# Two gated cross-attention layers with a routed feed-forward: reordering the work in and behind the routing stage

## The chip, the cores and the metric

The kernel runs on one core of a Trainium2 chip. The metric is the device time of one execution in microseconds (us).

## The reference, cut to what matters

Four sequences of 1024 rows with 256 features go through two layers. Layer 0 is a cross-attention over 64 keys, then a feed-forward whose heavy half is applied only to rows that a router picks. Layer 1 is a second cross-attention, then a gate layer that keeps the 32 largest of 256 softmax scores in two branches.

```
x = x + tanh(g_xattn[0]) * xattn0(layernorm(x), ctx)
x = x + tanh(g_ffn[0])   * ffn0(layernorm(x))
x = x + tanh(g_xattn[1]) * xattn1(layernorm(x), ctx)
x = x + tanh(g_ffn[1])   * ffn1(layernorm(x))

ffn0(x):
    light = gelu(rms_norm(x) @ w1_light + b1_light) @ w2_light + b2_light      # every row, hidden 128
    s = x @ routing_token                                                      # [4, 1024]
    50 times: a = const - eps * logsumexp((s + b) / eps);  b = -relu(s + a)
    score, idx = top_k(exp((s + a + b) / eps), 256)                            # 256 rows of each sequence
    heavy = gelu(rms_norm(x[idx]) @ w1_heavy + b1_heavy) @ w2_heavy + b2_heavy # hidden 1024
    return light + scatter(heavy * gate(score), idx)
```

Only the part from the end of the first attention to the start of the second is changed: light half, routing, heavy half, and the first steps of the second attention.

## The kernel before, in words

The five engines run hand-written instruction streams (one function each, under `@block.tensor`, `@block.scalar`, `@block.vector`, `@block.gpsimd`, `@block.sync`), tied together by semaphores. An engine works strictly in the order that is written, so a wait holds up everything behind it on the same engine. The rows of x stay in SBUF as 32 tiles of 128 rows. A chunk is four tiles (512 rows, eight chunks), a batch is one sequence (eight tiles).

The stretch in question, in its order of time:

- Keys and values of the second attention: PE projects them (L1389, L1400), ACT copies the keys out, DVE computes the low part of the keys (`keys_low`) and, in `values`, adds the value bias and masks the values (L1298, L1300), all of it ahead of `route()`.
- Routing, `route()`: PE lays the logits out (`lay_out`, L1585), then spreads the logits of each batch to rows (`spread_logits`, L1654), which ACT copies out (`save_rows`). DVE iterates in four blocks of 12, 12, 12 and 14 iterations (`route_iteration`). Between two blocks ACT computes a logarithm (`relevel`) and a new set of exponentials (`lane_exp`).
- Beside the iterations run two other things. Ranks: 32 compares of 1024 columns (16 on GpSimd, L459, 16 on DVE, L1067) fill four buffers, and PE counts each (`count_above`, L1626, eight small products); a buffer is written again when its compare has been counted. Light half: for each of eight chunks PE transposes the rows (L1596), ACT copies them out (L739), PE multiplies (L1604), ACT applies gelu (L741). ACT does two chunks in each block, between a load of the gelu table (L753) and a load of the logarithm and exponential table (L756).
- Selection: some 20 small DVE operations in a chain (L1111 to L1162) turn level and ranks into a slot for each picked row. GpSimd at that time clears two buffers (L463) and builds the masked keys `k16` (`keys16`, L402).
- Light half out: PE multiplies each chunk by the second light weight (`light_out`, L1616), DVE adds it to x (`light_to_x`, L1074), two tiles at a time. Before that DVE builds the key pairs (L964).
- Heavy half: GpSimd scatters the rows of 32 tiles to DRAM (L473, one indirect DMA a tile), SP loads the 256 picked rows of a batch, PE transposes and multiplies (L1683, L1695, L1706), ACT applies gelu (L769), DVE scales (`save_heavy`), SP stores, GpSimd gathers back (L480), DVE adds to x (`add_heavy`, L1170), for the last batch GpSimd itself (L496). GpSimd also clears the gather buffer between two batches.
- Second attention: before a chunk can be projected, DVE takes statistics of its rows (`row_stats_of`), GpSimd makes the scale (`row_rstd`), ACT normalises (`normalize`, L639), PE transposes (`transpose_h`, L1411), ACT copies (`evac_hT`), PE projects the queries (L1417). From then on PE, ACT and DVE repeat one step per chunk.

## Time and profile before

| what | value |
|---|---|
| median of 3 runs | 736.81 us (735.18 to 737.52) |
| profiled execution, its own time | 736.02 us |
| span of its trace | 734.2 us |
| busy PE, DVE, ACT, POOL | 571.0, 518.3, 373.6, 452.5 us |

The span runs from the first to the last instruction; the 1.8 us between it and the execution's own time lie around it. The busy times are sums over stages of quite different kinds, so no one of them is the bound of the whole.

### The profile page before, as it was taken

The page shows a single profiled execution, that of the slowest core. Times are in us where ns is not written, and L with a number is a line of the kernel's source. Part 1 is how long each engine was busy: PE and PEld are TensorE (multiplying, and loading weights), DVE is VectorE, ACT ScalarE, POOL GpSimd, SP SyncE. Part 2 cuts the span into 40 slices and gives each one's busy share as a digit, 9 for nine tenths or more (in the row PEclk, how much of TensorE's full clock was granted, in tenths as well). Part 3 has the DMA queues.
Part 4 walks back from the last instruction along what each step waited for, and adds up shares of the span by engine and source line. Part 5 has one row for each costly group of instructions (what it writes and reads, how often), then busy time and mean ns, then how long its engine had stood idle before and what let it go on. Part 6 is the DMA issues. An engine that isn't in the chain of part 4 may idle for free.

```text
span 734.2 us, 11600 instructions
## 1 busy us (share of the span) xinstructions
PE 571.0 (78%) x3151; PEld 328.6 (45%) x3151; DVE 518.3 (71%) x1742; ACT 373.6 (51%) x811; POOL 452.5 (62%) x540
## 2 busy tenths in 40 slices
PE   4779999985866549996876999999856777677764
PEld 3325455543643336885523545444423434334432
DVE  2768887756768875132361767764569999999997
ACT  2647677632434400322345777757575555555553
POOL 2805555634777777757472565643247878888875
PEclk9989999999978859998997999999989999999996
DMA  8800000000000001211000000000000010010011
GB/s 287 319 1 1 1 1 1 1 8 1 2 1 0 1 4 42 69 46 31 27 15 1 1 0 1 1 1 2 1 0 1 0 35 24 0 58 0 21 37 57
DMA packets 15825, 20.27 MB, mean 28 GB/s; under 512 B 2296, under 2 KB 14108, under 8 KB 15520
## 3 DMA queue, kind: packets, MB, share of 16 engines
q1 hardware_dynamic: 11688, 16.20, 6.5%
q0 software_dynamic: 3072, 2.13, 1.0%
q10 hardware_dynamic: 1016, 1.33, 0.5%
q8 instruction: 26, 0.43, 0.2%
q14 instruction: 23, 0.19, 0.1%
HBM read 16.47 MB, written 9.45 MB: 35 GB/s over the span
## 4 chain that ended last, share of the span: by engine, by line
PE 42%; DVE 36%; issue 9%; ACT 6%; POOL 5%; DMA 1%; DVEq 0%; SPq 0%; ACTq 0%; POOLq 0%
DVE arena L1247 13%; DVE arena L1242 11%; PE bank L1417 6%; PE bank L1494 5%; PE bank L1478 4%; PE bank L1483 3%; PE bank L1460 3%; POOL big L480 3%; PE bank L1616 2%; PE bank L1604 2%; PE bank L1411 2%; DVE max L921 2%; PE bank L1706 2%; PE bank L1695 2%; PE bank L1430 1%
## 5 line engine op out<-in xcount | busy, mean ns | idle before, releaser
L921 DVE TENSOR_REDUCE max<-bank 128x8 bf16<-128x512 f32 x128 | 79.0, 679 | 0.8 <-PE bank L1430 0.8
L1247 DVE MATCH_REPLACE8 arena<-arena 128x256 f32<-128x256 f32 x192 | 76.2, 400 | 0.0
L1242 DVE MAX8 arena<-arena 128x8 f32<-128x256 f32 x192 | 70.5, 404 | 0.0
L1417 PE MATMUL bank<-arena,kvqo 128*128 128x512 f32 x128 | 63.1, 618 | 2.9 <-ACT arena L648 1.9
L1494 PE MATMUL bank<-kvqo,arena 128*128 128x256 f32 x256 | 61.8, 386 | 1.7 <-DVE arena L932 1.7
L639 ACT ACTIVATE arena<-x,shift,rstd 128x256 f32 (+1 forms) x64 | 33.2, 589 | 53.2 <-POOL shift L395 53.1
L459 POOL TENSOR_SCALAR arena<-big,logit 128x1024 bf16<-128x1024 f32 x16 | 45.2, 2842 | 18.4 <-PE bank L1626 15.7
L833 ACT ACTIVATE arena<-arena,minus_top 128x256 f32<-128x256 f32 x64 | 29.0, 500 | 53.4 <-DVE arena L1247 53.4
L1783 PE MATMUL bank<-gate_all,arena 128*128 128x256 f32 x128 | 43.3, 469 | 15.1 <-ACT arena L826 15.1
L532 POOL TENSOR_TENSOR arena<-arena 128x512 f32<-128x512 f32 x31 | 39.3, 1268 | 22.4 <-ACT arena L833 22.4
L1494 PEld LDWEIGHTS bank<-kvqo,arena 128*128 128x128 f32 x256 | 47.1, 190 | 11.6 <-issue 5.6
L932 DVE TENSOR_TENSOR arena<-bank,arena 128x512 f32<-128x512 f32 x32 | 22.1, 691 | 37.9 <-ACT arena L680 35.9
L1430 PE MATMUL bank<-arena 128*128 128x512 bf16 x128 | 39.3, 388 | 12.3 <-DVE max L921 8.8
L769 ACT ACTIVATE arena<-bank,consts 128x256 f32<-128x256 f32 x32 | 14.8, 471 | 59.1 <-PE bank L1695 59.1
L1769 PE MATMUL bank<-gate_all,big 128*128 128x512 f32 x64 | 39.3, 701 | 6.9 <-ACT arena L820 4.4
L938 DVE TENSOR_TENSOR x<-x,bank 128x512 f32<-128x512 f32 (+1 forms) x32 | 21.8, 682 | 26.5 <-PE bank L1494 26.5
L473 POOL DMA_INDIRECT rows_in<-normed,slot x32 | 31.5, 984 | 13.9 <-issue 9.1
L480 POOL DMA_INDIRECT big<-rows_out,slot x32 | 32.3, 1010 | 10.9 <-issue 9.4
L678 ACT ACTIVATE arena<-bank 128x512 f32<-128x512 f32 x32 | 19.4, 605 | 36.3 <-PE bank L1478 36.3
L449 POOL TENSOR_TENSOR x<-x,out_bias 128x1024 f32<-128x1024 f32 x16 | 37.7, 2360 | 0.2
L390 POOL TENSOR_SCALAR var_eps<-mean_var 128x4 f32<-128x4 f32 x16 | 3.8, 235 | 54.5 <-DVE mean_var L912 54.1
L1417 PEld LDWEIGHTS bank<-arena,kvqo 128*128 128x128 f32 x128 | 22.1, 191 | 33.6 <-issue 28.5
(251 smaller groups left out, 1530.7 us busy)
## 6 DMA issues: line engine op xcount, KB each, us to landing
x<-in_x SPq DMA_DIRECT2D x1, 3072.0 KB, 22.6
out<-x SPq DMA_DIRECT2D x3, 1024.0 KB, 4.4
heavy_w<-in_heavy_w SPq DMA_DIRECT2D x1, 2048.0 KB, 11.4
arena<-rows_in SPq DMA_DIRECT2D x4, 257.0 KB, 2.8
x<-in_x SPq DMA_DIRECT2D x2, 512.0 KB, 9.5
kvqo<-in_kvqo SPq DMA_DIRECT2D x2, 512.0 KB, 9.2
kvqo<-in_kvqo SPq DMA_DIRECT2D x1, 1024.0 KB, 13.4
rows_out<-arena SPq DMA_DIRECT2D x4, 256.0 KB, 2.2
```

Of the source, the lines that this page charges most:

```text
L449: pool.tensor_tensor(rows, rows, out_bias[:, :].unsqueeze(1).to_broadcast([P, CHUNK_TILES, DIM]), ALU.add).then_inc(s["biased"], 1)
L459: pool.tensor_scalar(larger16[k % 4], logit_rows[:, k // 8, :], logit[:, k:k + 1], None, ALU.is_lt).then_inc(compared[0], 1)
L480: pool.indirect_dma_start(heavy_rows[b % 2][:, t - 8 * b, :], None, rows_out[b], bass.IndirectOffsetOnAxis(ap=slot[:, t:t + 1], axis=0), b ...
L532: pool.tensor_tensor(taken, expw[e], taken, ALU.subtract).then_inc(G["taken_ready"], 1)
L921: dve.tensor_reduce(max16[:, t, :, 2 * m:2 * m + 2], quad[j % 4][:, :].rearrange("p (i r k) -> p i r k", i=4, r=2), AX_X, ALU.max).then_in ...
L1242: dve.max(top8[:, r, br, :], source).then_inc(top_step, 1)
L1247: dve.match_replace(work[e][:, cols], top8[:, r, br, :], source, FOUND).then_inc(top_step, 1)
L1417: mm = pe.matmul(front[m][:, :], Wq[l][:, k, m * P:(m + 1) * P], hT[:, k, :], start=(k == 0), stop=(k == KH - 1))
L1430: mm = pe.matmul(quad[j % 4][:, :], q16[:, m, t * P:(t + 1) * P], k16[:, ds(b, 1), m, :, :].rearrange("p a h k -> p (a h k)"), start=True, ...
L1494: mm = pe.matmul(out, yT[:, m, t * P:(t + 1) * P], Wo[l][:, m, :], start=(i == 0 and m == 0), stop=(i == 1 and m == KH - 1), skip_group_ch ...
L1769: pe.matmul(mid[e][:, :], groups[t // 4][:, t % 4 * P:(t % 4 + 1) * P], lin_bd[:, :], start=True, stop=False)
L1783: mm = pe.matmul(out_banks[e][:, 0:DIM], sparseT[:, k, :], gate_w[:, k, :], start=(k == 0), stop=(k == KH - 1))
```

## The change

What it does, part by part:

1. Values of the second attention: the bias goes into the product as one more small product on PE (row `BV` of `bias3`), and ACT copies the halves out (`values1`) instead of DVE's add and mask. DVE's `keys_low` moves into `route()`, behind the first exponentials' arguments.
2. Routing: ACT takes chunk 0, then 1 and 2, then 3 and 4, then 5, 6, 7 in the four blocks. It stores the light hidden values without gelu (`light_held`), and applies all eight gelus in place behind the last exponential. The table loads in the blocks are gone.
3. Compares: five of each batch's eight go to GpSimd, three to DVE, with rings of six and of four buffers. PE counts eight compares in a fixed order (`COUNT_ORDER`) behind every second chunk.
4. GpSimd has no clears and no `keys16` any more: DVE clears (`clear`) and builds the keys between the light additions. DVE's light additions come ahead of key pairs and gate weights.
5. GpSimd behind the scatter: the bias of the output is scaled first, then gathers with `row_rstd` between them: batch 0, half of batch 1, scale 1, other half, scale 2, batch 2, scale 3, batch 3. DVE adds the last heavy batch, behind the first two chunks of the attention.
6. Start of the second attention: the first transposes, their copy, and the second normalisation move into the last heavy batch. Statistics of chunks 1 and 2 move ahead of the heavy part's last steps.

The diff, cut to its core:

```diff
+        COUNT_ORDER = [(0, 0), (1, 0), (0, 1), (1, 1), (0, 2), (0, 3), (1, 2), (0, 4)]
+        POOL_TILES, DVE_TILES = 5, 3
+        counted_after = {(who, n * (DVE_TILES if who else POOL_TILES) + i): 8 * n + at0 + 1
+                         for n in range(BATCH) for at0, (who, i) in enumerate(COUNT_ORDER)}
...
             def route_rows():
-                for k in range(0, TILES, 2):
-                    if k % 8 == 0:
-                        pool.wait_ge(rows_sb, 2 * (k // 8) + 2)
-                    if k >= 4:
-                        pool.wait_ge(counted, k - 3)
-                    pool.tensor_scalar(larger16[k % 4], logit_rows[:, k // 8, :], logit[:, k:k + 1], None,
+                for q in range(BATCH * POOL_TILES):
+                    n, i = divmod(q, POOL_TILES)
+                    if i == 0:
+                        pool.wait_ge(rows_sb, 2 * n + 2)
+                    if q >= 6:
+                        pool.wait_ge(counted, counted_after[0, q - 6])
+                    pool.tensor_scalar(larger16[0][q % 6], logit_rows[:, n, :], logit[:, 8 * n + i:8 * n + i + 1], None,
                                        ALU.is_lt).then_inc(compared[0], 1)
-                for i in range(2):
-                    clear(i)
-                step.settle()
-                keys16(S[1], range(BATCH))
                 pool.wait_ge(slot_ready, 1)
...
+                gate_out_bias(1)
                 pool.wait_ge(light_added, 2 * CHUNKS)
-                for b in range(BATCH - 1):
-                    gather(b)
-                    if b == 1:
-                        row_rstd(S[1], 1)
-                    if b < 2:
-                        pool.wait_ge(mixed, b + 1)
-                        clear(b)
-                        step.settle()
+                gather(0)
+                gather(1, range(4))
+                row_rstd(S[1], 1)
+                gather(1, range(4, 8))
                 row_rstd(S[1], 2)
-                gather(BATCH - 1)
-                pool.wait_ge(gathered[BATCH - 1], 16 * 8)
-                pool.tensor_tensor(x[:, TILES - 8:, :], x[:, TILES - 8:, :], heavy_rows[1][:, :, :], ALU.add).then_inc(mixed, 1)
+                gather(2)
+                row_rstd(S[1], 3)
+                gather(3)
...
# ACT
-                    act.activation(light_gT[n], mid[0][:, :], ACT.Gelu, bias=ffn0_cols[:, 4:5]).then_inc(light_g, 1)
+                    step.did(act.activation(light_gT[n], mid[0][:, :], ACT.Identity, bias=ffn0_cols[:, 4:5]))
+                    step.settle()
+                    act.sem_inc(light_held, 1)
...
+                def values1():
+                    for b in range(BATCH):
+                        act.wait_ge(S[1]["v_ps"], b + 1)
+                        for r in range(2):
+                            half = slice(64 * r, 64 * r + 64)
+                            heads = lambda ap: ap.rearrange("p (h r d) -> p h r d", r=2, d=HEAD_DIM)[half, :, r, :]
+                            ins = act.activation(heads(v_all[:, b, :]), heads(mid[b % 2][:, 0:DIM]), ACT.Copy)
+                        ins.then_inc(S[1]["v_sb"], 1)
-                save_rows(0)
+                values1()
                 lane_exp(0)
-                for n in range(len(ROUTE_BLOCKS)):
-                    act.preload_act_table_set("gelu_and_others")
-                    for i in range(2):
-                        light_chunk(2 * n + i)
-                    act.preload_act_table_set("natural_log_exp_and_others")
+                for n, chunks in enumerate(((0,), (1, 2), (3, 4), (5, 6, 7))):
+                    for i in chunks:
+                        light_chunk(i)
                     relevel(n)
...
                 act.preload_act_table_set("gelu_and_others")
+                for n in range(CHUNKS):
+                    act.activation(light_gT[n], light_gT[n], ACT.Gelu).then_inc(light_g, 1)
...
                 heavy(BATCH - 1)
+                act.wait_ge(picked_read, 1)
+                evac_hT(S[1], 0)
+                normalize(S[1], 4, 1)
...
# DVE, route()
                 exp_args()
+                keys_low(S[1], 1)
...
-                        if j % 3 == 0 and j < 12:
-                            compare(2 * n + j // 6, 1 if j % 6 == 0 else 3)
+                        if j in (2, 5, 8):
+                            compare(n, j // 3)
...
# DVE, behind route()
+                    for n in range(CHUNKS):
+                        for g in range(2):
+                            light_to_x(n, g)
+                        if n % 2 == 1:
+                            keys16(s, n // 2)
+                    copy_picked(0)
+                    gate_picked(0)
+                    for i in range(2):
+                        dve.memset(heavy_rows[i][:, :, :], 0.0).then_inc(cleared, 1)
                     key_pairs(s)
...
-                    for n in range(CHUNKS):
-                        for g in range(2):
-                            light_to_x(n, g)
...
                     row_stats_of(s, 0, 0, step)
+                    clear(0)
                     copy_picked(3)
                     save_heavy(2)
                     gate_picked(3)
+                    dve.sem_inc(picked_read, 1)
+                    row_stats_of(s, 4, 1, step)
                     add_heavy(1)
+                    dve.wait_ge(mixed, 2)
+                    row_stats_of(s, 8, 2, step)
+                    clear(1)
                     save_heavy(3)
                     add_heavy(2)
...
                 chunk_pair(0, True, True)
                 if l == 0:
                     gate_ffn0()
+                else:
+                    add_heavy(BATCH - 1)
...
# PE
+                    if l == 1:
+                        mm = pe.matmul(mid[b % 2][:, 0:DIM], ones16[:, :], bias3[:, BV, :], start=False, stop=True)
...
-                for n in range(CHUNKS):
-                    light_hidden(n)
+                for n in range(BATCH):
+                    light_hidden(2 * n)
+                    light_hidden(2 * n + 1)
+                    for who, i in COUNT_ORDER:
+                        count_above(n, who, i)
...
                     if b + 1 < BATCH:
                         transpose_picked(b + 1)
+                    else:
+                        pe.wait_ge(S[1]["k_low"], KH)
+                        transpose_h(S[1], 0)
                     pe.wait_ge(heavy_done, b + FIRST)
```

## Rows read from the trace of the kernel before

**Rows 1.** Second iteration block: us; PE, PEld, DVE, ACT, POOL busy; clock; DMA; GB/s

```profile
211.60:227.50 15.90, 10.24 (x88) 6.61 (x88) 12.96 (x67) 6.07 (x10) 10.81 (x5) 0.71 0.00 1
```

**Rows 2.** Timeline of the routing's start: start, us, engine, line, operation [idle before]

```profile
183.85 1.99 PE L1400 MATMUL bank<-kvqo,ctx_all 128*128 128x256 f32 x8 [2.70 <-DVE arena L1300]
187.26 0.27 PE L1585 MATMUL bank<-lanes_in,consts 128*32 128x32 f32 x8 [1.42 <-DVE lanes_in L1079]
190.30 0.25 DVE L1054 TENSOR_SCALAR_CACHE_REDUCE lane_capped<-lane_exps 128x32 f32<-128x32 f32 x1 [1.15 <-ACT lane_exps L732]
191.07 0.83 DVE L1067 TENSOR_SCALAR arena<-big,logit 128x1024 bf16<-128x1024 f32 x1
```

**Rows 3.** Groups from 177 to 270 us: count, busy us, mean ns, idle before

```profile
L459 POOL TENSOR_SCALAR arena<-big,logit 128x1024 bf16<-128x1024 f32 x16 | 45.2, 2842 | 18.4 <-PE bank L1626 15.7 <-ACT big L728 2.8
L1067 DVE TENSOR_SCALAR arena<-big,logit 128x1024 bf16<-128x1024 f32 x16 | 15.1, 941 | 1.9 <-PE bank L1626 1.4
L1626 PE MATMUL bank<-ones,arena 128*128 128x1 bf16 x256 | 9.8, 165 | 15.7 <-DVE arena L1067 15.7
L753 ACT ACT_TABLE_LOAD x4 | 5.1, 1283 | 0.1
```

**Rows 4.** Timeline of the second block of iterations

```profile
210.88 0.23 ACT L732 ACTIVATE lane_exps<-lane_args 128x33 f32<-128x33 f32 x1 [2.54 <-DVE lane_args L1049]
...
213.56 3.78 PE L1604 MATMUL bank<-arena,light_w 128*128 128x512 f32 x4
...
217.61 1.95 PE L1596 MATMUL bank<-consts,normed 128*128 128x128 f32 x8
...
220.73 1.98 PE L1604 MATMUL bank<-arena,light_w 128*128 128x512 f32 x4 [0.78 <-ACT arena L739]
...
227.26 0.23 ACT L732 ACTIVATE lane_exps<-lane_args 128x33 f32<-128x33 f32 x1 [2.31 <-DVE lane_args L1049]
```

**Rows 5.** Timeline of the selection

```profile
256.67 9.85 POOL L402 TENSOR_TENSOR arena<-arena,consts 128x512 bf16<-128x512 f32 x8
257.33 0.16 DVE L1111 TENSOR_SCALAR minus_a<-bank 128x4 f32<-128x4 f32 x1 [0.48 <-PE bank L1669]
...
258.06 1.17 DVE L1116 TENSOR_SCALAR args<-args 128x32 f32<-128x32 f32 x1
...
265.38 1.18 DVE L1135 CAST flag<-arena 128x32 bf16<-128x32 f32 x1
```

**Rows 6.** Timeline from the light additions to the third heavy batch

```profile
268.75 1.20 PE L1616 MATMUL bank<-light_w,arena 128*128 128x256 f32 x2
...
270.95 1.25 POOL L473 DMA_INDIRECT rows_in<-normed,slot  x1 [4.44 <-DVEq L1164]
...
289.44 0.69 DVE L1074 TENSOR_TENSOR x<-x,bank 128x512 f32<-128x512 f32 x1 [0.40 <-PE bank L1617]
...
306.27 7.07 PE L1695 MATMUL bank<-arena,heavy_w 128*128 128x256 f32 x32
...
312.19 1.06 POOL L480 DMA_INDIRECT big<-rows_out,slot  x1 [0.31 <-issue]
...
320.74 7.07 PE L1695 MATMUL bank<-arena,heavy_w 128*128 128x256 f32 x32
...
324.43 2.29 DVE L1170 TENSOR_TENSOR x<-x,big 128x2048 f32<-128x2048 f32 x1 [1.65 <-DMA big<-rows_out,slot]
```

**Rows 7.** Timeline of the last heavy batch and the attention's first chunk

```profile
343.37 2.07 ACT L639 ACTIVATE arena<-x,shift,rstd 128x256 f32<-128x256 f32 x4 [15.05 <-POOL shift L395]
...
345.86 5.42 PE L1695 MATMUL bank<-arena,heavy_w 128*128 128x256 f32 x16 [7.02 <-ACT arena L769]
...
392.38 1.97 PE L1411 MATMUL bank<-consts,arena 128*128 128x128 f32 x8 [8.04 <-ACT arena L639]
```

**Rows 8.** The chain that ended last: the next two transposes of that kind

```profile
411.51 1.04 PE bank L1411 x8
...
428.74 1.04 PE bank L1411 x8
```

131 lines of the change are left out of this document (67 added, 64 removed).

## Prediction

> **What bounds the kernel now.** I went through the chain of waits first, then took its stretches from 183 to 412 us one by one in the timeline. Outside them the change edits nothing but loads and bias rows. Inside, a different thing ends last in each stage, so shares of busy time say little.
>
> At the start of routing PE has two value batches to go and sits idle for 2.70 us until DVE has masked the earlier ones; the logits are laid out at 187.26 and the first iteration starts at 190.30 [rows 2]. In an iteration block no engine is full: DVE is busy 12.96 of 15.90 us, and TensorE's granted clock is 0.71, between its levels of 1.2 and 2.4 GHz [rows 1]. The block's order shows why: exponentials, then a product of 3.78 us (PE had been idle), transposes, a second product of 1.98 us (full clock), a log, exponentials again, 16.4 us in all [rows 4]. So ACT and PE with the light chunks set the length, and ACT loads two tables in it [rows 3]. In the selection DVE alone is the path, and operations on 32 columns take 1.17 us while GpSimd builds keys [rows 5]. The light half is PE's pace (DVE waits 0.40 for each), the heavy half too, at 14.47 us a batch [rows 6]. Two holes follow: PE waits 7.02 us in the last heavy batch, behind an ACT normalisation that itself waited for GpSimd's scale, and 8.04 us in the attention's first chunk, for the same kind of scale [rows 7].
>
> **The change part by part.** Times are of the profiled execution (736.02 us); "lead" is how much earlier than before a point is reached.
>
> *Start of routing.* PE was free at 183.85 - 2.70 = 181.15 and the last two batches take 1.99 [rows 2]. Eight passes in 1.99 make 0.25 each; the bias is one more pass a batch at bf16, between 0 and 0.25, and I take 0.1, so 0.4. ACT's two half copies a batch are about 0.3 each (33 columns cost 0.23 [rows 4], 256 columns 0.52 [rows 7]), less than PE needs for a batch, so they hide under PE. Layout at 183.5, lead 3.7 (bounds 2.9 to 4.1). The moved key remainder on DVE falls into its wait for the exponentials (1.15 [rows 2]); if that cover went it would cost under 1. First iteration at about 186.5.
>
> *Iteration blocks.* An iteration takes 0.77 (190.30 to 191.07 [rows 2]) and a DVE compare 0.94 on average [rows 3]. DVE alone needs 12 x 0.77 + 3 x 0.94 = 12.1. From the second product's end (222.71) to the next exponentials is 4.55 [rows 4]; without one table load (1.28 [rows 3]) and the last store (some 0.7) the turn is 2.6. So DVE by itself makes 14.7 a block. ACT and PE: the old 16.38, less two loads (2.57), plus six more groups of counts between the two chunks. 256 counts take 9.8 us [rows 3], so 48 cost 1.8: 15.6. I take 15.6, since the engines alternate as in [rows 4].
>
> Exponentials then come at 186.5 + 14.7 = 201.2 (the first block has one chunk, DVE sets it), 216.8 and 232.4. The last block holds three chunks: 13.0 for two and 4.4 for the third (copies 1.1, product 1.98, store 0.7, rest of the transposes 0.6). The third product ends at 249.1, 64 counts take 2.5, and the level is on DVE at 252.0 instead of 257.33 [rows 5]. Lead 5.3.
>
> GpSimd's compares are the other candidate: 20 x 2.84 = 56.8 [rows 3] from about 187.1. PE counts some 5.3 us after a block's exponentials, so the ring of six holds compares 7, 12 and 17 for 2.4, 1.4 and 1.4, and the last compare ends at 249.1, level with PE. Nothing is to spare there: each further microsecond on either lands on the path. Bounds: 14.7 a block gives lead 8.8; the second product also at 3.78 in every block gives -1.9.
>
> *Selection.* Five operations, 258.06 to 265.38, take about 1.0 more than the 0.16 of a small one without a GpSimd instruction beside it [rows 5]. With GpSimd waiting for the slots, 4.9 come back (bounds 3 to 5). ACT's eight gelus need a load and some 0.6 each, about 6.3, under a chain of some 7.5, and PE's first product needs only the first of them. Lead 10.2.
>
> *Light half.* Sixteen steps of 0.69 + 0.40 = 1.09, of which the first two run at half clock (1.20 for two products at the start, so 2.1 a step): 19.5, where 20.7 were spent [rows 6]. That 1.1 was the wait behind key pairs, now returned. But eight key operations, 0.69 each by the addition of the same size, come in four pairs between the additions; 1.38 against 0.40 of slack stalls PE 1.0 in each of three, 3.0 together (bounds 0 to 4). The fourth pair holds the first copy of picked rows, 0.7. Lead 10.2 + 1.1 - 3.0 - 0.7 = 7.6. Clears and key pairs follow that copy with nearly nine microseconds until the next one, so they are free.
>
> *Heavy half.* Scatters run at 1.29 each ((312.19 - 270.95) / 32 [rows 6]), from about 260.7 to 302. Batch 0's product ends at 298.7, scaled and stored by about 302 (an estimate, level with the scatters' end), so gather 0 runs to 312.3 and its addition (2.29) and statistics are done by 319. Half of gather 1 waits for its store (316.5), ends at 321.7, the scale at 323.6, ACT's normalisation at 325.7. Batch 3's products start at 327.6: the 7.02 hole closes with 1.9 to spare, and the second half is back from 5.42 to 3.54. Less 0.5 for the longer transposes: +8.4, lead 16.0.
>
> *Restart.* Transposes and copy ahead of the projection (2.3) leave the path. What is late next is the addition of batch 2, which DVE now has ahead of the first maxima: second scale at 333, eight gathers to 343.3, landed 345.3, added 347.6. That takes 1.1 back. Lead 17.2. The third scale is ready at 345, ahead of its use, so 8.04 goes, and the slow step after it (19.13 from 392.38 to 411.51, against 17.23 for the next [rows 7, 8]) gives 1.9. The addition of the last batch on DVE costs 2.29 less some 0.9 of slack, and the statistics moved ahead of the second chunk's maxima give back as much. Lead 27.1.
>
> Sum: 736.0 - 27.1 = 709. The profiled execution lies 0.8 under the median of the runs shown, which changes nothing here. Shifts under 0.3%, some 2 us, can't be told from no change.
>
> **A rule against it.** DVE's sixteen compares have a mean of 0.94, with GpSimd at its own compares of 2.84 for 45.2 us of the same 65; the first took 0.83 [rows 2, 3]. The Trainium skill, "SBUF — State Buffer", section "Who interferes with whom", says that a DVE operation in a two-port mode and a GpSimd operation exclude each other for a whole instruction. The trace bears it out only in part, since no mean near 2 is seen; by it the sum would be 719, the second rival's.
>
> **The rivals.**
>
> 1. *Routing gains nothing.* Count, ring and light chunks hold each other up, the second products run at 3.78 too, lead -1.9 instead of 5.3: 716. For it: PE idles longer in a block with one engine chain. Against: transposes ahead of the second product keep PE at work, and it ran at 1.98 [rows 4]. 14%.
> 2. *DVE's compares wait out GpSimd's.* GpSimd compares nearly without a break now. If each waits for half of one (1.42) on top of the 0.83 of the first, it costs 2.25 instead of 0.94, and three make a DVE block of 14.7 + 3.9 = 18.6: 3.0 more than forecast in each of three blocks, and 1 in the last, 719. Against: the mean of 0.94 [rows 3]. 6%.
> 3. *A hole stays.* The last heavy batch has 1.9 to spare. If the scale comes late, ACT is held as before, and up to 8.4 returns: 717. Or the third scale is late by as much. 9%.
> 4. *More than forecast.* Blocks at DVE's 14.7, keys hidden under PE's pace: 700. 10%.
> 5. *Slower than before.* GpSimd's DMA queue becomes the bound: DVE clears and builds keys beside its scatters now, and everything to the restart goes through 48 of them in a row. From 260.7 they end at 333 with their waits; the result is worse than before only when the second scale comes 27 later, at 360. That needs (360 - 260.7 - 3) / 48 = 2.0 each instead of 1.29; at 2.2 the time is 746. Against: the 1.29 were measured beside DVE's sixteen additions. 4%.
>
> Forecast, 702 to 714: 55%. That DVE, ACT and GpSimd each save nothing together (within 0.3% of before): 2%.
>
> **How the numbers follow.** 709 is the forecast's time. Low 699 takes in rival 4, high 720 rivals 1 to 3 with part of their spread; about two in ten stay outside, in mixed and worse cases. Faster 0.94, same 0.02, slower 0.04: all cases but the fifth, and the one of no change, end under 734.
>
> **What would show it.** Right: layout near 183.5; no table load among the iterations; blocks of 15 to 16 us between exponentials; the five slow operations of the selection near 0.2; no ACT wait in the last heavy batch; the first chunk's transposes without a wait of 8. Wrong: GpSimd's last compare after 252, a DVE wait of several microseconds on counts, or additions of batch 2 later than 350.

## The result, and the profile after

The changed kernel takes 717.49 us (median of four runs, 717.26 to 718.41), the kernel before 737.16 beside it: a ratio of 0.974, 95% interval 0.972 to 0.976, so faster, by 19.7 us. The forecast was 709, in a range of 699 to 720. The profiled execution is one of 718.41 us with a span of 716.6. Up to the end of the heavy part it keeps the forecast's times within a microsecond (lead 15.2 there, from 358.24 to 343.06, for 16.0); most of the 8.5 us that are missing are missing behind it.

Timeline of the changed kernel, routing and selection (start, us, engine, line, operation, idle before), the answer to [rows 2, 4, 5]:

```profile
184.49 0.27 PE L1620 MATMUL bank<-lanes_in,consts 128*32 128x32 f32 x8
186.68 0.23 ACT L730 ACTIVATE lane_exps<-lane_args 128x33 f32<-128x33 f32 x1 [1.52 <-DVE lane_args L1064]
201.21 0.23 ACT L730 ACTIVATE lane_exps<-lane_args 128x33 f32<-128x33 f32 x1 [2.40 <-DVE lane_args L1064]
210.92 3.78 PE L1641 MATMUL bank<-arena,light_w 128*128 128x512 f32 x4 [1.18 <-ACT arena L737]
216.85 0.23 ACT L730 ACTIVATE lane_exps<-lane_args 128x33 f32<-128x33 f32 x1 [1.10 <-DVE lane_args L1064]
231.83 0.23 ACT L730 ACTIVATE lane_exps<-lane_args 128x33 f32<-128x33 f32 x1 [2.06 <-DVE lane_args L1064]
237.16 11.30 POOL L467 TENSOR_SCALAR arena<-big,logit 128x1024 bf16<-128x1024 f32 x4 [1.12 <-PE bank L1661]
237.38 1.43 DVE L1083 TENSOR_SCALAR arena<-big,logit 128x1024 bf16<-128x1024 f32 x1
250.78 0.15 DVE L1118 TENSOR_SCALAR lane_log<-lane_log 128x1 f32<-128x1 f32 x1 [5.29 <-ACT lane_log L746]
251.93 0.16 DVE L1128 TENSOR_SCALAR minus_a<-bank 128x4 f32<-128x4 f32 x1 [0.48 <-PE bank L1709]
252.35 0.18 DVE L1133 TENSOR_SCALAR args<-args 128x32 f32<-128x32 f32 x1
260.20 1.25 POOL L472 DMA_INDIRECT rows_in<-normed,slot  x1 [11.74 <-DVEq L1181]
```

The blocks between the exponentials take 14.53, 15.64 and 14.98 us (14.7, 15.6 and 15.6 were forecast), with no table load among them. The second light product of the second block (L1641, 210.92) takes 3.78 us, where the forecast had 1.98; the window over this block (the same columns as in [rows 1]) has a granted clock of 0.57:

```profile
201.00:217.00 16.00, 12.23 (x88) 7.15 (x88) 11.66 (x69) 4.02 (x10) 15.16 (x6) 0.57 0.00 0
```

DVE waits 5.29 us for the last logarithm: the light chunks, not its iterations, set the last block. The level stands at 251.93 (forecast 252.0), and the selection's slow operations of [rows 5] are at 0.18.

The heavy part, the answer to [rows 6, 7]:

```profile
282.93 8.86 PE L1735 MATMUL bank<-arena,heavy_w 128*128 128x256 f32 x32 [1.18 <-DVE arena L1200]
325.67 2.07 ACT L637 ACTIVATE arena<-x,shift,rstd 128x256 f32<-128x256 f32 x4 [4.42 <-POOL shift L402]
328.14 7.07 PE L1735 MATMUL bank<-arena,heavy_w 128*128 128x256 f32 x32
```

The hole of 7 us in the last heavy batch is gone: the normalisation ends at 327.74 and the products start at 328.14 without a wait. The first batch takes 8.86 where the kernel before took 7.17 and the later batches take 7.07, at a granted clock of 0.81 over 283 to 292 us, a mean between TensorE's levels of 1.2 and 2.4 GHz.

And the restart of the attention, where it goes wrong (GpSimd, DVE and PE together):

```profile
333.05 2.10 POOL L398 TENSOR_SCALAR minus_mean<-mean_var 128x4 f32<-128x4 f32 x1
348.96 2.29 DVE L1187 TENSOR_TENSOR x<-x,big 128x2048 f32<-128x2048 f32 x1 [4.83 <-DMA big<-rows_out,slot]
352.49 2.48 DVE L935 TENSOR_REDUCE max<-bank 128x8 bf16<-128x512 f32 x4
352.72 1.94 PE L1446 MATMUL bank<-consts,arena 128*128 128x128 f32 x8 [4.46 <-DVE q_low L958]
361.80 4.66 POOL L456 TENSOR_TENSOR x<-x,out_bias 128x1024 f32<-128x1024 f32 x2
363.23 3.52 DVE L1388 TENSOR_SCALAR kvqo<-kvqo,gates 128x512 f32<-128x512 f32 x1
367.49 2.38 PE L1465 MATMUL bank<-arena 128*128 128x512 bf16 x4 [2.35 <-DVE max L935]
397.33 2.37 POOL L559 TENSOR_TENSOR x<-x,bias 128x1024 f32<-128x1024 f32 x1
397.99 3.87 DVE L1187 TENSOR_TENSOR x<-x,big 128x2048 f32<-128x2048 f32 x1
```

Three things stand there. The addition of batch 2 (L1187, 348.96) is later than forecast, and everything that restarts the attention is queued behind it on DVE. The scale of the output weights (L1388) takes 3.52 us; it takes 0.47 in E8 below. It starts inside two GpSimd additions of the output bias (L456, 361.80 to 366.46) and ends just behind them, and the second chunk's maxima are queued behind it. The last batch's addition takes 3.87; batch 2's, of the same form, took 2.29. The chain of waits gives the steps that follow, the answer to [rows 8] (start, us, what):

```profile
372.89 1.04 PE bank L1446 x8
...
390.00 1.02 PE bank L1446 x8
...
410.81 1.04 PE bank L1446 x8
```

Steps of 17.1 and 20.8: the second should have been 17.2 as well. From there on both kernels keep 17.2 a step, and the gate layer is unchanged, so the lead that the last of these three rows has against the last of [rows 8], 17.9 us, is the result.

Windows of the same stretch (us; PE, PEld, DVE, ACT, POOL busy; granted clock; DMA; GB/s):

```profile
350.00:360.00 10.00, 7.28 (x22) 4.19 (x23) 7.45 (x11) 3.10 (x5) 8.00 (x8) 0.66 0.09 20
360.00:365.00 5.00, 3.79 (x23) 1.26 (x21) 3.19 (x3) 4.73 (x10) 4.67 (x4) 1.00 0.08 18
365.00:372.00 7.00, 4.61 (x17) 1.01 (x20) 6.53 (x9) 1.67 (x5) 1.45 (x1) 0.53 0.00 0
```

Over and behind PE's wait of 4.46 us the clock is down to a mean of 0.66, around the wait for the scale to 0.53: each stall is paid a second time in slower products (the eight transposes at 352.72 take 1.94, the same eight in E3, behind a wait of 0.63, take 1.07).

### The profile page after: what moved, and what is told of

Read it like the earlier page. It is cut to its first block, busy times and chain, and to the rows that moved or that the text cites. A ratio compares the mean times of both kernels' runs of the same rounds, so it can differ in the third digit from the quotient of the medians.

```text
span 716.6 us, 11616 instructions
## 1 busy us (share of the span) xinstructions
PE 581.0 (81%) x3155; PEld 331.3 (46%) x3155; DVE 523.8 (73%) x1743; ACT 369.9 (52%) x819; POOL 449.3 (63%) x531
## 4 chain that ended last, share of the span: by engine, by line
PE 46%; DVE 36%; issue 7%; ACT 6%; POOL 2%; DMA 2%; DVEq 0%; ACTq 0%; SPq 0%; POOLq 0%
DVE arena L1269 13%; DVE arena L1264 12%; PE bank L1452 6%; PE bank L1529 5%; PE bank L1513 5%; PE bank L1518 4%; PE bank L1641 3%; PE bank L1735 3%; PE bank L1749 3%; PE bank L1495 3%; PE bank L1446 2%; PE bank L1465 2%; DVE max L935 2%; PE bank L1651 2%; DMA kvqo<-in_kvqo 1%
## 5 line engine op out<-in xcount | busy, mean ns | idle before, releaser
L1269 DVE MATCH_REPLACE8 arena<-arena 128x256 f32<-128x256 f32 x192 | 78.1, 420 | 0.0
L1264 DVE MAX8 arena<-arena 128x8 f32<-128x256 f32 x192 | 72.5, 424 | 0.0
L467 POOL TENSOR_SCALAR arena<-big,logit 128x1024 bf16<-128x1024 f32 x20 | 57.7, 2902 | 2.8 <-PE bank L1661 2.6
L1826 PE MATMUL bank<-gate_all,arena 128*128 128x256 f32 x128 | 44.8, 482 | 15.1 <-ACT arena L840 15.1
L1465 PE MATMUL bank<-arena 128*128 128x512 bf16 x128 | 41.5, 404 | 15.0 <-DVE max L935 11.4
L472 POOL DMA_INDIRECT rows_in<-normed,slot x32 | 34.0, 1062 | 21.2 <-DVEq L1181 11.7
L779 ACT ACTIVATE arena<-bank,consts 128x256 f32<-128x256 f32 x32 | 15.2, 474 | 55.6 <-PE bank L1735 55.6
L1641 PE MATMUL bank<-arena,light_w 128*128 128x512 f32 x32 | 26.0, 958 | 15.7 <-ACT arena L737 15.7
L1826 PEld LDWEIGHTS bank<-gate_all,arena 128*128 128x128 f32 x128 | 26.1, 226 | 26.2 <-ACT arena L840 23.2
```

Of the source, the lines that this page charges most:

```text
L467: pool.tensor_scalar(larger16[0][q % 6], logit_rows[:, n, :], logit[:, 8 * n + i:8 * n + i + 1], None, ALU.is_lt).then_inc(compared[0], 1)
L1264: dve.max(top8[:, r, br, :], source).then_inc(top_step, 1)
L1269: dve.match_replace(work[e][:, cols], top8[:, r, br, :], source, FOUND).then_inc(top_step, 1)
L1465: mm = pe.matmul(quad[j % 4][:, :], q16[:, m, t * P:(t + 1) * P], k16[:, ds(b, 1), m, :, :].rearrange("p a h k -> p (a h k)"), start=True, ...
L1641: mm = pe.matmul(mid[0][:, :], w1l[:, k, :], hT[:, k, :], start=(k == 0), stop=(k == KH - 1))
L1826: mm = pe.matmul(out_banks[e][:, 0:DIM], sparseT[:, k, :], gate_w[:, k, :], start=(k == 0), stop=(k == KH - 1))
```

## The experiments

All times are medians, with the kernel before at 736.3 to 736.7 beside the experiments and at 737.2 beside the changed kernel; brackets behind a time hold its ratio to the kernel before and that ratio's 95% interval. Steps are read from the timeline of one execution each: from the first heavy product to the second transposes of the attention's rows (PE L1446, "restart"), and on to the third, fourth and fifth, which the text calls the steps to the first, second and third chunk (0, 1 and 2 in the table).

| kernel | us | heavy to restart | to chunk 0 | to chunk 1 | to chunk 2 |
|---|---|---|---|---|---|
| before | 737.2 | 76.02 | 24.67 | 19.07 | 17.22 |
| changed | 717.5 | 69.79 | 20.10 | 17.11 | 20.82 |
| E1 scale early | 710.4 | 69.01 | 14.48 | 17.11 | 20.02 |
| E2 last addition on GpSimd | 717.8 | 69.90 | 24.02 | 17.10 | 17.24 |
| E3 addition of batch 2 later | 705.3 | 65.96 | 14.05 | 17.10 | 20.01 |
| E4 all three | 703.7 | 65.96 | 14.06 | 17.10 | 17.22 |
| E7 routing alone | 727.9 | 76.53 | 24.60 | 19.35 | 17.23 |
| E8 GpSimd waits for the scale | 711.7 | 69.86 | 15.79 | 17.10 | 21.27 |
| E10 E1 and E2 | 707.9 | 69.03 | 14.41 | 17.10 | 17.24 |
| E9 E4, keys moved | 700.1 | 66.46 | 14.05 | 17.11 | 17.23 |
| E11 one operand on GpSimd | 715.0 | 69.76 | 17.51 | 17.09 | 20.02 |

**E1, the scale early.** The line is moved, nothing else:

```diff
                     dve.tensor_scalar(bias1[:, :], bias1[:, :], gates[:, 3:4], None, ALU.mult).then_inc(gate_ready, 1)
+                    dve.wait_ge(attn_w_in[l], 16)
+                    dve.tensor_scalar(Wo[l][:, :, :], Wo[l][:, :, :], gates[:, 2 * l:2 * l + 1], None, ALU.mult).then_inc(wo_ready, 1)
...
-                dve.wait_ge(attn_w_in[l], 16)
-                dve.tensor_scalar(Wo[l][:, :, :], Wo[l][:, :, :], gates[:, 2 * l:2 * l + 1], None, ALU.mult).then_inc(wo_ready, 1)
+                if l == 0:
+                    dve.wait_ge(attn_w_in[l], 16)
+                    dve.tensor_scalar(Wo[l][:, :, :], Wo[l][:, :, :], gates[:, 2 * l:2 * l + 1], None, ALU.mult).then_inc(wo_ready, 1)
```

> The changed kernel with one line moved: VectorE scales the second layer's output weights right behind the gate layer's bias, in the stretch of the heavy products, instead of behind the second chunk's queries. The changed kernel took 717.5 us. Theory A (VectorE standing behind GpSimd's additions of the output bias set the first chunk's end): the 3.52 us that this instruction took there leave the path, the second chunk's maxima start at about 363.3 to 363.9 instead of 366.7, and the time is 714.2 to 714.9. Rival B (GpSimd's late queue or the last batch's gathered rows set the loop's start, and the scale only filled a hole): the later chunks keep their times, and the time is 717 to 718.

710.42 us (ratio to before 0.965, 0.962 to 0.967). Theory A holds and is too small: the step to the first chunk falls by 5.62, not by some 3. The scale's own 3.5 are gone, and the clock, 0.53 in the changed kernel's window 365 to 372, is 1.00 from 355 on. The other 2.1 go with the clock; no run takes the two apart.

**E2, the last batch's addition on GpSimd.**

```diff
                 for c in range(2):
                     add_out_bias(s, c)
+                if l == 1:
+                    pool.wait_ge(mixed, BATCH - 1)
+                    pool.wait_ge(gathered[BATCH - 1], 16 * 8)
+                    pool.tensor_tensor(x[:, TILES - 8:, :], x[:, TILES - 8:, :], heavy_rows[1][:, :, :], ALU.add).then_inc(mixed, 1)
...
-                else:
-                    add_heavy(BATCH - 1)
```

> The changed kernel with the last batch's addition given back to GpSimd, behind its two additions of the output bias; VectorE's addition between the chunk pairs is gone. Theory A (that addition stood on the path between the second and the third chunk): the step from the second chunk's transposes to the third's falls from 20.8 us to the steady 17.2, and the time is 713.5 to 714.5. Rival B (what is late there is GpSimd, whose reciprocal roots for the third chunk come behind its normalised rows and the bias of the gate layer): the step stays at 20 to 21 us, or GpSimd's extra 4.7 us come back in the first chunk, and the time is 717 to 720.

717.77 us: both theories have half of it. The step to the third chunk falls by 3.58, as A has it, and the step to the first grows by 3.92, as B allowed. This is the experiment's timeline at that place:

```profile
362.21 4.66 POOL L456 TENSOR_TENSOR x<-x,out_bias 128x1024 f32<-128x1024 f32 x2
363.67 7.93 DVE L1392 TENSOR_SCALAR kvqo<-kvqo,gates 128x512 f32<-128x512 f32 x1
366.82 4.49 POOL L578 TENSOR_TENSOR x<-x,big 128x2048 f32<-128x2048 f32 x1
372.35 1.18 PE L1467 MATMUL bank<-arena 128*128 128x512 bf16 x2 [6.76 <-DVE max L939]
```

The unplanned find: with one GpSimd addition more in the row, the same scale takes 7.93 us instead of 3.52, and it ends 0.29 behind the last addition (366.82 + 4.49 = 371.31). Here it waits for the whole row of them. In the profiles of E5 and E6, where it began 0.3 us behind the start of the first of two, it took 4.68 and 4.69.

**E3, the addition of batch 2 behind the first maxima.**

```diff
                     save_heavy(3)
-                    add_heavy(2)
...
                 for j in range(8):
                     row_max(s, 0, j)
+                if l == 1:
+                    add_heavy(2)
```

> The changed kernel with the third batch's addition moved on VectorE from before the first queries to behind the first chunk's eight maxima. Theory A (the addition waits 4.83 us for the gathered rows and holds the maxima, and they hold the loop): the first maximum starts at about 348.7 instead of 352.5, the time falls by 3.7 from that alone, and by up to 2.9 more because the output weights' scale then falls before GpSimd's additions of the bias: 710.9 to 713.8. Rival B (the wait only moves: the first exponentials wait for the same addition, and GpSimd's last gathers still end at 362): the time is 716.5 to 718.

705.25 us (0.955, 0.953 to 0.958), better than A's best. The restart comes 3.83 earlier, as A has it, and the next step falls by 6.05:

```profile
352.54 2.28 DVE L1187 TENSOR_TENSOR x<-x,big 128x2048 f32<-128x2048 f32 x1
353.14 2.54 POOL L480 DMA_INDIRECT big<-rows_out,slot  x1 [0.30 <-issue]
356.85 0.48 DVE L1389 TENSOR_SCALAR kvqo<-kvqo,gates 128x512 f32<-128x512 f32 x1
360.91 4.69 POOL L456 TENSOR_TENSOR x<-x,out_bias 128x1024 f32<-128x1024 f32 x2
```

The scale now comes 4 us ahead of GpSimd's additions and takes 0.48. So E3 moves two things at once: the addition out of the restart, and the scale out of GpSimd's additions.

**E4, the three together.** The edits of E1, E2 and E3.

> The three moves together: the output weights' scale early, the third batch's addition behind the first maxima, the last batch's addition on GpSimd. Theory A, with each of the three losses on one path and in a row: 3.7 + 2.9 + 3.6 = 10.2 us below the changed kernel, 707.3, in a range of 705.5 to 709.5; that would give back what the forecast of 709 missed. Rival B (one later bound, GpSimd's queue behind its last gathers, stands behind all three): 713 to 717.

703.69 us (0.953, 0.951 to 0.956), 13.8 under the changed kernel where 10.2 were expected. The window over the restart shows what was not in that sum:

```profile
347.00:357.00 10.00, 7.79 (x42) 3.45 (x41) 8.98 (x13) 6.52 (x11) 7.53 (x8) 1.00 0.08 18
```

Without the stalls the clock stays at its upper level. The losses are not independent either: E3 alone takes away what E1 takes away, because it moves the scale out of the way, so only E2's 2.8 us come on top of it in the third step (20.01 to 17.22), and of those 1.6 show in the medians.

**E5, GpSimd busy in the selection.** Zeros and 16-bit keys go back to GpSimd, behind the last count; DVE's are taken out.

```diff
+                pool.wait_ge(counted, TILES)
+                for i in range(2):
+                    pool.memset(heavy_rows[i][:, :, :], 0.0).then_inc(cleared, 1)
+                keys16(S[1], range(BATCH))
                 pool.wait_ge(slot_ready, 1)
...
-                        if n % 2 == 1:
-                            keys16(s, n // 2)
                     copy_picked(0)
                     gate_picked(0)
-                    for i in range(2):
-                        dve.memset(heavy_rows[i][:, :, :], 0.0).then_inc(cleared, 1)
                     key_pairs(s)
```

> The changed kernel with one part undone: GpSimd again writes the zeros of the gathered rows and makes the 16-bit keys, from the last count on, so beside VectorE's selection; VectorE has neither the key pairs between the light additions nor the two memsets. Theory A (GpSimd's two-input work holds VectorE's small instructions in the selection, as the forecast priced it): the slots come 4.9 us later than in the changed kernel, the three stalls of TensorE of 0.5 us between the light products go, the first heavy product starts 3.4 us later, and the time is 719.5 to 722.5. Rival B (the small instructions are slow in the kernel before for another reason): slots as in the changed kernel, the first heavy product 1.5 us earlier, 715 to 717.5.

720.61 us, as A has it in the sum. The selection's rows:

```profile
252.67 1.63 DVE L1142 TENSOR_SCALAR arena<-args 128x32 f32<-128x32 f32 x1
254.23 9.82 POOL L409 TENSOR_TENSOR arena<-arena,consts 128x512 bf16<-128x512 f32 x8
254.35 1.19 DVE L1147 SCALAR_TENSOR_TENSOR arena<-arena 128x32 f32<-128x32 f32 x1
255.58 0.19 DVE L1149 TENSOR_REDUCE part_sum<-arena 128x4 f32<-128x32 f32 x1
264.13 0.18 DVE L1170 CAST flag<-arena 128x32 bf16<-128x32 f32 x1
266.81 1.25 POOL L476 DMA_INDIRECT rows_in<-normed,slot  x1 [2.76 <-DVEq L1185]
287.39 7.17 PE L1735 MATMUL bank<-arena,heavy_w 128*128 128x256 f32 x32 [0.78 <-DVE arena L1204]
```

Operations that took 0.17 to 0.19 in the changed kernel take 0.9 to 1.6; a reduction of one operand (0.19) is untouched, and so is the cast behind the last key (0.18). The first scatter comes at 266.81 instead of 260.20, 6.6 later, more than the 4.9 of the forecast, since here the zeros stand in the selection as well. From the level on, the first scatter comes 15.6 us later here, 8.3 in the changed kernel and 13.6 in the kernel before. Each slow operation ends just behind the GpSimd instruction that runs: the one at 254.35 ends at 255.54, behind the first of eight key instructions of 1.25 us that follow one another to 264.05. The first heavy product starts 4.5 later, but its batch then runs in 7.17 us instead of 8.86.

**E6, gelu back in the blocks**, with a table load on either side of the light chunks of a block.

```diff
-                    step.did(act.activation(light_gT[n], mid[0][:, :], ACT.Identity, bias=ffn0_cols[:, 4:5]))
+                    step.did(act.activation(light_gT[n], mid[0][:, :], ACT.Gelu, bias=ffn0_cols[:, 4:5]))
...
+                    act.preload_act_table_set("gelu_and_others")
                     for i in chunks:
                         light_chunk(i)
+                    act.preload_act_table_set("natural_log_exp_and_others")
                     relevel(n)
...
-                for n in range(CHUNKS):
-                    act.activation(light_gT[n], light_gT[n], ACT.Gelu).then_inc(light_g, 1)
+                act.sem_inc(light_g, CHUNKS)
```

> The changed kernel with gelu back in the four blocks of iterations, with its table loads (one before the light chunks of a block, one behind them); the pass of gelu behind the blocks is gone. Theory A (ScalarE's and TensorE's chain of the light chunks sets the blocks, VectorE waits for the logarithm): two loads of 1.28 us more in each block, 2.56 x 4 less the 0.5 that the first block has free, so the levels come 9.8 us later and the time is 726 to 728.5. Rival B (VectorE's iterations set the blocks and the loads fall into ScalarE's waits for TensorE): 0 to 3 us more, 717.5 to 720.5.

722.80 us (single runs from 718.5 to 727.0), between the theories in the time. The blocks decide for A:

```profile
186.70 0.23 ACT L730 ACTIVATE lane_exps<-lane_args 128x33 f32<-128x33 f32 x1 [1.52 <-DVE lane_args L1065]
204.05 0.23 ACT L730 ACTIVATE lane_exps<-lane_args 128x33 f32<-128x33 f32 x1 [2.13 <-DVE lane_args L1065]
222.16 0.23 ACT L730 ACTIVATE lane_exps<-lane_args 128x33 f32<-128x33 f32 x1 [1.99 <-DVE lane_args L1065]
239.93 0.23 ACT L730 ACTIVATE lane_exps<-lane_args 128x33 f32<-128x33 f32 x1 [1.85 <-DVE lane_args L1065]
```

17.35, 18.11 and 17.77: 2.82, 2.47 and 2.79 more than in the changed kernel, about two loads each. The first heavy product starts 10.0 later (292.90). Of that, 1.7 come back in the first heavy batch (7.17 again); the span is 8.6 longer in the profiled execution, the median 5.3. The profiled run is the slowest of the four, at a mean granted clock of 0.916; the fastest, 718.5, ran at 0.929. Why the clock differs between them is not settled.

**E7, routing alone**: gathers, zeros, scales and the last addition in the order of before behind the heavy part.

> The changed kernel with its order behind the heavy part undone: gathers, zeros, reciprocal roots and the last addition stand on GpSimd as in the kernel before, the first chunk's transposes and the second's normalised rows behind the heavy part as before. What is left of the change is the routing. Theory A (two separate gains that add up): the lead of 8.8 us at the first heavy product stays to the end, 737.0 - 8.8 = 728.2, in a range of 726.5 to 730; the order behind the heavy part is then worth 10 to 12 us of the whole 19.5. Rival B (behind the heavy part the kernel waits for GpSimd's gathers, which have a length of their own from the scatters on, so that an earlier start is worth less): 731 to 737.

727.92 us (0.988, 0.987 to 0.990): A. The steps behind the first heavy product are those of before within 0.6. So what comes ahead of the heavy products is worth 8.5 and the order behind the heavy part 10.4.

**E8, GpSimd waits for the scale.**

```diff
+                if l == 1:
+                    pool.wait_ge(wo_ready, 2)
                 for c in range(2):
                     add_out_bias(s, c)
```

> The changed kernel with one wait more: GpSimd's two additions of the second layer's output bias wait until VectorE has scaled the output weights; the order on every engine is unchanged. Theory A (the 3.52 us of that scale are GpSimd's addition held against it): the scale takes 0.5 to 0.6 us, the second chunk's maxima start about 2.9 us earlier, and the time falls as far as it did with the scale moved early, to 709.5 to 712. Rival B (the scale is slow for another reason, the last gathers' writes, say): it takes 3 us or more again, and the time is 717 to 721.

711.71 us: A. DVE's order is unchanged, and only the GpSimd additions are held back:

```profile
360.88 0.47 DVE L1390 TENSOR_SCALAR kvqo<-kvqo,gates 128x512 f32<-128x512 f32 x1
361.36 3.08 DVE L937 TENSOR_REDUCE max<-bank 128x8 bf16<-128x512 f32 x5
361.44 4.67 POOL L456 TENSOR_TENSOR x<-x,out_bias 128x1024 f32<-128x1024 f32 x2 [2.05 <-DVE kvqo L1390]
```

0.47 instead of 3.52, for one wait of 2.05 us on an engine that nobody is waiting for. With E2, this makes the cause shown and not only argued. The maxima, which read banks, keep their pace beside the same additions (five in 3.08). Of the 5.8 us in the median the four steps of this execution show 3.8; it also reached the first heavy product 2.43 earlier (280.50), and ahead of that the edit changes nothing, so that part is spread between executions.

**E9, the keys behind the light half**, on top of E4.

```diff
-                        if n % 2 == 1:
-                            keys16(s, n // 2)
                     copy_picked(0)
                     gate_picked(0)
+                    for b in range(BATCH):
+                        keys16(s, b)
+                    key_pairs(s)
+                    dve.wait_ge(s["k16_ready"], BATCH * KH)
+                    dve.wait_ge(s["k_pairs"], 4)
+                    copy_picked(1)
                     for i in range(2):
                         dve.memset(heavy_rows[i][:, :, :], 0.0).then_inc(cleared, 1)
-                    key_pairs(s)
...
-                    dve.wait_ge(s["k16_ready"], BATCH * KH)
-                    dve.wait_ge(s["k_pairs"], 4)
-                    copy_picked(1)
```

> The kernel with the three moves together (703.7 us), and VectorE's eight instructions for the 16-bit keys moved from between the light additions to behind the first picked rows' copy, its two memsets and the scaling of the gate layer's weights behind the second copy. Theory A (the keys stall TensorE's light products three times by 0.5 us and hold the first copy by another 0.4): the first heavy product starts 1.9 us earlier, and the time is 701.8; if that also keeps the clock up through the first heavy batch, as in the run with the keys on GpSimd (7.17 us for its first products where the others have 8.86), 700.1. Rival B (the keys now hold the second copy, and the second batch's products wait for it): 703 to 705.

700.14 us (0.950, 0.947 to 0.952), the lowest median of all, 36 under the kernel before beside it and 17 under the changed one. Against E4 it is not clear of noise: the single runs overlap (696.3 to 702.6, and 697.6 to 704.7).

```profile
278.23 7.17 PE L1741 MATMUL bank<-arena,heavy_w 128*128 128x256 f32 x32 [0.78 <-DVE arena L1204]
...
278.92 4.91 DVE L1326 TENSOR_TENSOR arena<-arena,consts 128x512 bf16<-128x512 f32 x8
```

From the first exponentials to the first heavy product it is 93.85 us (184.38 to 278.23), in E4 95.36 (186.38 to 281.74): 1.5, not the 1.9 expected. The first batch runs in 7.17 as A's second half has it; in this execution a later heavy batch is slower instead (the step to the restart is 66.46, not 65.96 less 1.7), and the routing began 2.0 earlier than in E4, though ahead of it the edit changes nothing. What the move of the keys is seen to give is 1.5, not the whole 3.6 between the medians.

**E10, E1 and E2 together.**

> The changed kernel with two of the three moves: the output weights' scale early and the last batch's addition on GpSimd; the third batch's addition stays ahead of the first maxima. Theory A (with the addition on GpSimd alone nothing was gained only because the scale stood against one addition more): the two gains now add up, the step from the second to the third chunk is 17.2 us, and the time is 710.4 less 2.8 to 3.6, 706.8 to 707.6. Rival B (GpSimd's longer queue in the first chunk costs the loop's start by itself): 709.5 to 713.

707.91 us, 0.3 above A's range and 1.6 under B's; the steps are A's. With the scale out of the way GpSimd's third addition costs nothing, and E2's edit, worth nothing alone, is worth 2.5.

**E11, one operand on GpSimd**, for the second layer's first two chunks.

```diff
                 for c in range(2):
-                    add_out_bias(s, c)
+                    if l == 0:
+                        add_out_bias(s, c)
+                    else:
+                        pool.wait_ge(s["h_ready"], c + 1)
+                        rows = x[:, c * 4:c * 4 + 4, :].rearrange("p a d -> p (a d)")
+                        pool.tensor_scalar(rows, rows, 1.0, None, ALU.mult).then_inc(s["biased"], 1)
```

> The changed kernel with GpSimd's two additions of the output bias for the second layer's first two chunks replaced by a product with the constant 1.0, the same rows in and out but one operand instead of two; those two chunks' output bias is left out. Theory A (what holds VectorE's scale of the output weights is GpSimd's second operand: the compares in routing, with one operand, held VectorE's compares little): the scale takes 0.5 to 0.8 us and the first chunk comes as early as with the scale moved, 709.5 to 712. Rival B (any GpSimd instruction of this length holds it): the scale takes 2 to 5 us again and the time is 716 to 720.

715.01 us (two runs), neither theory:

```profile
360.92 5.72 POOL L579 TENSOR_SCALAR x<-x 128x1024 f32<-128x1024 f32 x2
362.42 1.59 DVE L1393 TENSOR_SCALAR kvqo<-kvqo,gates 128x512 f32<-128x512 f32 x1
```

The scale takes 1.59 and ends at 364.01, just behind the first of the two products (half of 5.72: 363.8). It waits for the one that runs, not for the row. So the second operand is not all of the cause: one operand held the scale too. That it decides whether DVE gets in between two GpSimd instructions is not shown either, for in E5 small DVE instructions got in between key instructions that have two operands.

## Why the prediction was right, and where it was not

**Start of routing: right.** The layout is at 184.49, not 183.5, but this execution's first attention ended 1.25 later (PE L1424 at 178.78, before 177.53). The bias pass costs the 0.1 that was taken: it is 0.27 long, but the next product starts 0.1 behind its start (181.37, 181.47).

**Iteration blocks: right in the sum, not in its terms.** The blocks took 14.5, 15.6 and 15.0, and the level stands at 251.93 for 252.0. E6 shows that ScalarE's and TensorE's chain of the light chunks sets them: two table loads put into that chain make a block 2.5 to 2.8 longer. But the forecast let the second product of a block run at 1.98 as in [rows 4], and it ran at 3.78, 3.56 and 3.78 (210.92, 225.16, 241.54), the first of them with a granted clock of 0.57 over its block. In the second block that is 1.8 too little, and the sum came out because the way from that product's end to the next exponentials was 2.15 (214.70 to 216.85), where 4.55 less a table load makes 3.27, and the counts added 1.3 instead of 1.8. That is luck: rival 1's sign was there, and only its price was not.

Rival 2, from the Trainium skill's rule that a DVE operation in a two-port mode and a GpSimd operation exclude each other ("SBUF — State Buffer", section "Who interferes with whom"), did not come in this stage: DVE's twelve compares have a mean of 0.89 (nine of them 0.75) beside GpSimd's twenty of 2.90. The trace says more than a mean, though. A DVE compare of the changed kernel that began within 0.9 us of the start of a GpSimd compare ended its wait 0.91 behind that start (at 237.38, 0.22 behind 237.16, it took 1.43), and one that began later ran in 0.75.

**Selection: right in its cause and size.** The slow ones took 0.18 instead of about 1.2, and the way from the level to the first scatter is 5.35 shorter than before, for 4.9. E5 prices it at 6.6 with the zeros in it. One reading was wrong: the 0.16 at 257.33 in [rows 5] is not without GpSimd beside it, since the keys run from 256.67. It reads a bank; its like in E5 took 0.16 beside the zeros as well.

**Light half: a term too large.** The key pairs were forecast to stall PE 1.0 in each of three places; they stall it 0.48, 0.48 and 0.52. The lead at the first heavy product is 8.76 (forecast 7.6). E9 gives back 1.5 of them.

**Heavy half: right but for the clock.** The hole in the last batch closed, with 0.4 to spare and not 1.9, since the first scale was ready at 325.63 instead of 323.6. The first batch at 8.86, where the kernel before had 7.17, was not in the sum.

**Restart: the step that failed.** The lead at the third chunk was forecast at 27.1 and measured at 17.9, 9.2 less; 0.8 of that came from the heavy part. By the steps of the table it was lost in three places, 2.2 up to the restart (that 0.8 among them), 3.5 in the first chunk and 3.6 in the third. Three terms were mis-sized.

- *The addition of batch 2* was put at 345.3 to 347.6; it came at 348.96 to 351.25. The forecast let GpSimd's second scale be ready at 333; it was ready at 336.6, one of its instructions of 0.23 taking 2.10 beside DVE's addition of batch 1 (L398, above); the first scale had come 2.0 late already. The lead at the first maxima was 13.8, not 17.2. That this addition should not stand ahead of the maxima at all, E3 shows: 3.83 there.
- *The wait of 8.04 in the first chunk goes* was right, but another took its place: the scale of the output weights, 3.52 beside GpSimd's additions (E8: 0.47). In the kernel before it fell beside the issue of a gather and took 0.61. The step counted which instructions are late, not what a DVE instruction meets on GpSimd at its new time.
- *The last batch's addition on DVE* was put at 2.29 less what is given back, so at nothing. It took 3.87 beside GpSimd's addition of the gate layer's bias (L559), and the step to the third chunk took 20.8 instead of 17.2 (E2, E4, E10: 17.2). That L559 makes it 3.87 fits its times in every run that has the pair (3.85 to 3.87), but no run moved L559.

Here, then, the Trainium skill's rule named above holds, and at a higher price than it states: it speaks of one whole instruction, and the scale stood through two (3.52) and three (7.93). The forecast had weighed the rule for the compares alone, found it borne out in part, and did not ask at which other places GpSimd's two-operand additions would come to lie beside DVE. That is the error of method behind the greater part of all three terms. A fourth loss was not in any term: with each stall the clock fell (0.66 and 0.53), and E1 and E4 gained more than the stalls' own length.

**The range held by its width.** 717.5 lies outside the forecast's own 702 to 714. It lies inside 699 to 720 because room had been made for rivals 1 to 3, whose times (716, 719, 717) it matches by chance: rival 1's slow products came without its price, rival 2 did not come among the compares, and rival 3's hole closed. Rival 4 came in neither part (the blocks of two chunks took 15.64 and 14.98, and the keys did stall PE); its two terms, 3.5 and 3.0 less, make 702.5, not 700. Rival 5 did not come; GpSimd's gathers stayed at 1.3 each, with single ones whose issue took 1.95.

## What to carry to other kernels

When an instruction moves, list what runs on GpSimd at its new time: a VectorE instruction of half a microsecond that works from SBUF to SBUF took 3.5 to 4.7 beside two GpSimd additions and 7.9 beside three, while reductions of a bank beside the same additions kept their pace. Put such instructions early, into a stretch in which GpSimd issues transfers, or let GpSimd wait for them if nobody waits for GpSimd. At a restart, put nothing ahead of the first product that the first product doesn't need: one addition moved by a few lines gave 12 us here (E3), part of it as clock and part because the scale behind it came clear of GpSimd's additions.

## What the runs showed of the hardware

- A VectorE `tensor_scalar` (128x512, f32, SBUF to SBUF) stood through a whole row of GpSimd's two-operand additions: 0.47 us with none, 3.52 to 4.69 with two, 7.93 with three. With one-operand products in their place it came in behind the first (1.59). It is not so for every pair: in E5 VectorE's instructions of 32 columns waited for the one key instruction that ran (1.25, two operands) and came in behind it, though more followed without a break. What sets the two apart is open.
- It goes both ways: GpSimd's 0.23 us `tensor_scalar` on 4 columns took 2.10 beside a VectorE addition of two SBUF operands, 2.29 long (E11's profile has 2.16 at the same place). So do its issues of gathers: one begun while such an addition ran ended 0.87 or 0.88 behind the addition's end, in every run that has one (E3: 353.14 + 2.54 = 355.68, the addition to 354.82; 1.95 in the changed kernel), and one begun just ahead of it took the usual 1.0.
- GpSimd's one-operand compares (f32 in, bf16 out, 2.84) hold VectorE's of the same form for their first 0.9 us, not for their length. All three slower ones in the changed kernel (1.43, 1.01, 1.43) and seven in the kernel before began in that stretch and ended 0.91 + 0.75 behind the GpSimd compare's start. Two in the kernel before (1.17, 1.18) began 2.21 behind it and do not fit. So such a mean says where the instructions met, not what a meeting costs. E11's product, also of one operand, held the scale almost to its end; why is not settled.
- The clock is part of the price of a stall. With the same instructions on PE, the step from the restart to the first chunk took 20.10 behind a stall of 4.46 and with one of 2.35 in it, and 14.06 behind one of 0.63 (E4). Runs of the two fastest kernels spread by 6 to 7 us (E4: 697.6 to 704.7; E9: 696.3 to 702.6), so single microseconds are read from the steps.
